# New VectorE durations in the scheduler of a fused transformer block, and a later start for the values' projection

**Trace summary.** One profiled execution on the slowest core, in us unless ns is written; L12 is line 12 of the kernel. 1 busy time (PEld: TensorE's weight loads), 2 busy tenths in 40 slices (PEclk: granted clock), 3 DMA queues, 4 the chain that ended last, 5 costly groups with the idle time before them and its releaser, 6 DMA issues.

```text
span 2152.5 us, 60527 instructions
## 1 busy us (share of the span) xinstructions
PE 1751.0 (81%) x22741; PEld 1083.3 (50%) x22741; DVE 1412.8 (66%) x4683; ACT 1067.2 (50%) x1749; POOL 1030.7 (48%) x1453
## 2 busy tenths in 40 slices
PE   3696888887698989788898978799787877987876
PEld 2363444444465656355464635455453645665443
DVE  4856775768467676767677676768676656636553
ACT  2263554554456555545465544555454444553422
POOL 5054345364326253744637374564626444364842
PEclk9697998998899999899999988999998988998988
DMA  8226455344445544354554454455453555366310
GB/s 185 64 71 152 110 133 126 79 88 100 102 108 122 129 116 108 99 126 120 119 132 116 108 127 116 106 141 127 114 121 90 138 129 136 95 168 163 119 56 27
DMA packets 201537, 246.71 MB, mean 115 GB/s; under 512 B 28119, under 2 KB 162824, under 8 KB 195104
## 3 DMA queue, kind: packets, MB, share of 16 engines
q1 hardware_dynamic: 190300, 226.12, 43.8%
q0 software_dynamic: 7168, 14.69, 2.4%
q10 hardware_dynamic: 3780, 2.03, 0.4%
HBM read 148.69 MB, written 91.71 MB: 112 GB/s over the span
## 4 chain that ended last, share of the span: by engine, by line
PE 32%; POOL 19%; DMA 14%; DVE 12%; issue 11%; SPq 9%; ACT 2%; POOLq 0%; DVEq 0%; ACTq 0%
DMA q_stack<-q_bounce 7%; PE single L1309 7%; DMA h_sorted<-normed,rows_u 5%; SPq L1070 4%; POOL normed L1623 4%; PE banks L1275 3%; PE banks L1248 3%; DVE top L1832 3%; PE banks L1281 3%; PE banks L1365 3%; POOL y_rows L1723 3%; DVE near_sum L1849 2%; PE banks L1384 2%; POOL h_sorted L1713 2%; POOL rstd L1619 2%
## 5 line engine op out<-in xcount | busy, mean ns | idle before, releaser
L1518 ACT ACTIVATE probs<-banks 128x1024 f32<-128x1024 f32 (+2 forms) x768 | 665.5, 881 | 438.4 <-PE banks L1286 243.2
L1832 DVE TENSOR_REDUCE top<-banks 128x2 f32<-128x768 f32 (+3 forms) x384 | 392.2, 1043 | 190.4 <-PE banks L1254 186.3
L1248 PE MATMUL banks<-k_stack,q_stack 60*128 60x384 bf16 (+3 forms) x2048 | 295.7, 321 | 140.4 <-DMA q_stack<-q_bounce 80.6
L1309 PE MATMUL single<-probs,v_aug 128*32 128x512 f32 (+3 forms) x4096 | 394.3, 472 | 5.5 <-ACT probs L1518 4.0
L1275 PE MATMUL banks<-q_stack,k_stack 63*128 63x512 bf16 (+3 forms) x2048 | 309.7, 312 | 62.6 <-ACT probs L1518 26.8
L1689 POOL CAST m_parts<-top 128x16 bf16<-128x16 f32 x128 | 33.1, 259 | 521.2 <-DVE top L1832 317.2
L1849 DVE CUSTOM_DVE_ANT_0 near_sum<-banks,bias_qk,far_max 128x256 f32<-128x256 f32 x512 | 227.7, 482 | 9.0
L1248 PEld LDWEIGHTS banks<-k_stack,q_stack 60*128 60x128 bf16 x2048 | 94.6, 96 | 261.9 <-issue 138.3
L1838 DVE TENSOR_REDUCE far_max<-banks 128x2 f32<-128x256 f32 (+1 forms) x256 | 141.8, 554 | 102.0 <-PE banks L1248 101.4
L1281 PE MATMUL banks<-bias_two,pieces_bf 64*128 64x144 bf16 (+4 forms) x4096 | 201.5, 217 | 0.0
L1275 PEld LDWEIGHTS banks<-q_stack,k_stack 63*128 63x128 bf16 x2048 | 101.5, 94 | 192.8 <-issue 63.1
(11 more groups left out here) (175 smaller groups left out, 3118.3 us busy)
## 6 DMA issues: line engine op xcount, KB each, us to landing
wbuf<-in_expert_weights SPq DMA_DIRECT2D x163, 384.0 KB
k_stack<-k_bounce SPq DMA_DIRECT2D x64, 384.0 KB, 7.9
q_stack<-q_bounce SPq DMA_DIRECT2D x64, 384.0 KB, 9.3
k_bounce<-k_parts SPq DMA_DIRECT2D x64, 192.0 KB
q_bounce<-q_parts SPq DMA_DIRECT2D x64, 192.0 KB
h_sorted<-y_tiles SPq DMA_DIRECT2D x48, 256.0 KB, 2.8
h_tiles<-h_sorted SPq DMA_DIRECT2D x147, 64.0 KB, 1.9
y_sorted<-y_tiles SPq DMA_DIRECT2D x33, 256.0 KB, 4.0
```

Of the source, the lines that this page charges most:

```text
L1248: ins = mm(slot[:, e, keys * pr:keys * (pr + 1)], q_stack[p][rows(e, FIXED), pair, P * tile:P * tile + P], k_stack[p][rows(e, FIXED), pair ...
L1309: ins = mm(single[32 * j:32 * j + 2 * VCOL, P * kt:T], v_flat[WHEN[b, l] % 2][:, at:at + 2 * VCOL], probs[:, prob_index(b, l, g, kt) % PBU ...
L1518: nc.scalar.activation(dst, src, ACT.Exp, scale=SCALE).then_inc(exp_done, 1)
L1832: nc.vector.tensor_reduce(dst, scores, AX_X, ALU.max).then_inc(maxed[1], 1)
```

**Old kernel.**

| | before |
|---|---|
| time, median of 3 runs | 2160.78 us (2151.61 to 2160.97) |
| profiled execution: its own time, its span | 2154.27 us, 2152.5 us |
| TensorE matmul (PE) busy | 1751.0 us, 81% |
| VectorE (DVE) busy | 1412.8 us, 66% |
| ScalarE (ACT) busy | 1067.2 us, 50% |
| GpSimd (POOL) busy | 1030.7 us, 48% |
| mean granted TensorE clock | 0.912 of full speed |

**Computes.**

```python
x = x + _layernorm(attn(_layernorm(x), Wq, bq, Wk, bk, Wv, bv, Wp, bp, rel_bias_table))   # 16 heads of 8, rotary, relative bias, causal
x = x + _layernorm(ffn(_layernorm(x), ...))

def ffn(x, ...):
    h = layernorm(x, ln1_scale, ln1_shift)
    x = x + attention(h, wq, wk, wv, wo, bo)          # 16 heads of 8, causal, no bias
    h = layernorm(x, ln2_scale, ln2_shift)
    return x + moe_ff(h, gate_w, w1, w2, w3)          # 8 experts, 2 of them per token, silu
```

**Change tried.** The scheduler's durations for VectorE's part of a layer-0 max step go up, from 0.29, 0.48, 0.69, 0.82 to 0.36, 0.50, 0.76, 0.90 us per head for the four query tiles. In `needs`, the dependence of `project_v` on the values step of the attention two before, which releases the buffer that it writes, held for ScalarE's copy alone and now holds for TensorE's part too. An empty table `SHIFT` is added to the sorting of the steps; being empty it adds 0.0 to every key. No emitted instruction or semaphore wait is edited: only the order of steps and the choice of banks can come out differently.

```diff
+SHIFT = {}
+
+def moved(step):
+    kind = step[0]
+    return SHIFT.get((kind, step[2]) if kind in ("max", "exp", "values", "split_max", "turn_max") else kind, 0.0)
...
-    steps = [s for _, s in sorted(steps, key=lambda s: s[0])]
+    steps = [s for _, s in sorted(steps, key=lambda s: s[0] + moved(s[1]))]
...
-        dve = (0.29, 0.48, 0.69, 0.82)[tile] * 2 * pairs if l == 0 else (0.7, 1.22, 0.95, 1.22)[tile]
+        dve = (0.36, 0.5, 0.76, 0.9)[tile] * 2 * pairs if l == 0 else (0.7, 1.22, 0.95, 1.22)[tile]
...
     elif kind == "project_v":
         if engine == "pe":
             out.append((("to_channels", b, l), "act"))
-        elif older:
+
+        if older:
             out.append((("values", *older, GROUPS - 1, NT - 1), "pe"))
```

**Estimate beforehand.** TensorE was taken as busiest, 1751 of 2152.5 us, some 400 us idle. A tenth of about 190 us of waits back (15 to 20 us), almost nothing from the projection: 2144 us, range 2105 to 2185.

**Outcome.** Change in run time: +0.66%.

The changed kernel takes 2169.32 us (median of 7, 2161.26 to 2180.37) against 2156.06 us (median of 7, 2151.61 to 2160.97): a ratio of 1.0066, 95% interval 1.0037 to 1.0096. The prediction was 2144 us. One run of the kernel before, at a granted clock of 0.799, took 2212.21 us, far from all the others, and is left out of every figure.

A forecast was written before the change was run, and what follows sets the result against it.

The forecast's parts named there:

- the sign of the durations: New VectorE durations in the scheduler's layer-0 max steps were to make the kernel faster, by about 15 to 20 us.
- the table was short: Layer-0 max steps on VectorE: a head takes 370 ns against 0.29 us (first query tile), 503 ns against 0.48 (second).
- the waits that were named: TensorE's layer-0 waits: 48.0, 43.3, 27.1 us for VectorE's first pass, 72.4 us for GpSimd's split; together about 190 us.
- that a tenth of these 190 us comes off the end: TensorE's order puts other work before the waiting layer-0 steps, so about 15 to 20 us come back.
- should be worth almost nothing: Holding back the values' projection gains almost nothing; ScalarE's copy never waits for the older buffer, and may wait a few us longer.
- The rival named as the strongest: Reshuffled order; later first pass starves TensorE through maxima, GpSimd, exponentials: about 2195 us; slower by over 0.5% had chance 0.23.

**Why the prediction was wrong.**

**The main cause.** The new VectorE durations cost, and the later projection gains less than they cost. With the durations alone the kernel took 2188.95 us (+1.65%); with the projection held back alone 2140.74 us (-0.57%); with both 2169.32 us (+0.66%). The durations cost 32.9 us on the old order and 28.6 us on the one with the projection held back, so the two pairs of runs agree. The prediction had the sign of the durations wrong, expecting 15 to 20 us back from them, and it put the projection's gain at almost nothing.

**Right: the table was short, and the waits that were named would shrink.** TensorE's waits for VectorE's first pass and for the split of the maxima, 190.8 us before, are 177.8 us with the durations alone and 166.1 us with both halves; a tenth less was forecast.

**The step that failed: that a tenth of these 190 us comes off the end.** With the durations alone the waits shrank by 13.0 us and the kernel took 32.9 us longer. The step went wrong in two ways. It took the 190 us for idle time, but two of the four waits (48.0 and 43.3 us) are of weight loads, which wait in part while the matmul stream works and in part through the same stretch as the matmul behind them: only 116.3 us of the matmul stream's idle time lie under the four waits together, and 108.3 us with the new durations. And it put the other waits at nothing. With the durations alone the second pass's waits for ScalarE to give banks back rose from 71.6 to 116.5 us, in idle time of the matmul stream from 27.5 to 45.7 us: 18.2 us more there against 8.0 us less at the four waits. With both halves the idle time moved by -11.4 and +10.2 us, and TensorE's whole idle time fell by 3.9 us only, from 401.5 to 397.6. Order doesn't remove work, and here a wait removed at one neighbour came back at another.

**What was not in the sum: TensorE's clock.** The changed kernel has fewer short stalls and more long ones: those of 2 us and over went from 39 (206 us) to 48 (227 us). After one of 4.50 us three windows of 2 us in a row show a granted clock of 0.50 with TensorE busy throughout. The Trainium skill, "TensorE: Matmul & The Clock Gate", section "Part 1: The HAM clock gate", says that the throttled clock is the default and that activity releases it; the trace agrees, with 0.50 behind the stall and 0.97 in the fourth window. Time at half clock grew from 376 to 425 us, and the same 22741 matmuls were busy 14.8 us longer, with 49.4 us more of their time at half clock and 34.6 us less at full clock. When the long stalls were filled with matmuls whose results nobody uses, without a change of order, the granted clock rose to 0.939 and the changed kernel went from 2169.32 to 2156.76 us. Nothing but extra work was added, so the gain is best explained by the clock. The kernel before, filled the same way, stayed at its time (ratio 0.9996).

**How much of the loss the clock carries is open.** Of 48 runs of the kernel before, made beside the experiments, the 12 at a clock of 0.904 to 0.908 have a median of 2156.8 us and the 17 at 0.912 to 0.921 have one of 2150.0 us. At that rate, an estimate that takes the clock for the cause, the changed kernel's mean clock (0.903 against 0.911) is worth some 8 of its 13.3 us, and that of the kernel with the durations alone (0.908) some 3 of its 32.9 us. At equal clock a loss remains: the changed kernel's runs at 0.905 and 0.908 took 2169.32 and 2161.26 us, where the kernel before has the 2156.8 us. So the clock takes part in the loss of the combined change and hardly in that of the durations alone; there, longer chains between the engines remain as the explanation, and no run isolates them.

Nor is there a fixed price for half clock or for long stalls. The filling took 118 us of half clock from the kernel before without any gain, and why is not shown. The kernel with the projection held back alone has nearly as many long stalls as the changed one (46, 223 us), but 25 of them end at half clock against 35 of 48, it has 364 us of half clock, and it is the fastest of all. A kernel with the projection held back, and only the banks' hold lengthened, ran at clock 0.904 and still took 2155.34 us, with 392.4 us idle.

**Wrong: the projection "should be worth almost nothing".** The argument looked at ScalarE, which never waited for the older values' buffer. But a projection issued early held one of seven PSUM banks until ScalarE came to it, up to 63.6 us at a time and 283 us in all. Issued late it held them for under 4 us, and TensorE's idle time fell by 11.4 us with its busy time unchanged. That the gain comes from these banks fits, but isn't shown: only 3.5 us of TensorE's waits ended on that copy, and the projection's new place moves other work too. The idle time of the reader doesn't show how long a buffer is held; the distance between the two engines' rows does.

**The rival named as the strongest came true in its direction alone.** It said that new durations reshuffle everything and that the chain from the maxima through GpSimd starves TensorE, with a fifth more of the 190 us of waits and about 2195 us. TensorE did lose, but these waits shrank, GpSimd's among them (72.4 to 70.4 us with the durations alone), and what grew were the waits for ScalarE. That the durations alone came to 2188.95 us, near its number, is luck.

**A forecast that lay at hand.** The scheduler's own plan, which is there before anything runs, ends at 2184 us for the kernel before, 2192 us for the changed one, 2221 us with the durations alone and 2160 us with the projection held back alone. In proportion that is 2164, 2193 and 2133 us, and 2169.32, 2188.95 and 2140.74 us were measured: the right sign for the change and for both halves. It isn't always right: with durations of 0.25 to 0.78 us the plan ends earlier than before, at 2176 us, and the kernel took 2159.54 us, no gain.

**What of the durations does it.** With the projection held back, letting VectorE alone stay occupied longer in the scheduler's play cost 1.23%, lengthening only the banks' hold 0.73%, both 1.24%. So the placing of VectorE's work is enough for the loss. Moving the durations away from the measured ones, to 0.25 to 0.78 us, changed nothing that can be told from zero (ratio 1.0020, 0.9996 to 1.0043). Why a play with longer occupation makes TensorE wait more for ScalarE stays open; no run took that apart.

**What to carry to other kernels.**

A greedy list scheduler fed truer durations doesn't have to give a better order: here the durations nearer to the measured ones cost 1.2 to 1.7%, so each number changed in such a table wants a run of its own, and two edits in one change hide each other. Read the end of the scheduler's plan before building: here it had the sign of both halves. Don't add up waits of weight loads and matmuls as if each were idle time. Look for buffers held by finished work, by the distance from the writer's row to the reader's, before retuning durations: moving the work that held them was worth 0.57%. And compare orders at equal granted clock, over several runs, before the clock is called the cause.

**What the runs showed of the hardware that was not expected.**

Two orders of the same matmuls, with idle time equal within 1%, differed by 14.8 us of TensorE busy time at granted clocks of 0.912 and 0.901, with 49.4 us more of it at half clock. Extra matmuls that raised the clock from 0.90 to 0.94 paid for themselves in one order (-12.6 us, with TensorE busy 83.1 us longer) and brought nothing in the other. One and the same kernel, in 48 runs, had mean clocks from 0.904 to 0.921, and its runs at 0.912 and above were some 7 us faster than those at 0.908 and below.
